# Two work items of each slot placed between three products instead of behind them, in a deformable-convolution kernel

### What does this kernel compute?

```python
def deform_conv(x, dy, dx, w, pad=1, dil=1):
    ...
    py = hh - pad + dil * ki + dy
    px = ww - pad + dil * kj + dx
    sampled = bilinear_sample(x, py, px)
    return jnp.einsum('nckhw,ock->nohw', sampled, w.reshape(w.shape[0], C, 9))

dy1, dx1 = build_offset(conv2d(x, w_tm1, b_tm1), conv2d(x, w_tr1, b_tr1))
out = deform_conv(x, dy1, dx1, w_dc1)
out = jax.nn.relu(group_norm(out, g1, be1, GROUPS))
dy2, dx2 = build_offset(conv2d(out, w_tm2, b_tm2), conv2d(out, w_tr2, b_tr2))
out = deform_conv(out, dy2, dx2, w_dc2)
out = group_norm(out, g2, be2, GROUPS)
return jax.nn.relu(out + residual)
```

### What was edited?

`accumulate` gets the slot's list of items and makes the first one behind the corner products and the second behind the cross products; the rest of the list is made behind all three as before. In slots 0 to 5 these two are the y items. In slot 6 the list begins with `px`, `py`, and in slot 7 with `px`, `yc`; the last pass has no items in slots 6 and 7. The order of the items among themselves stays.

```diff
-            def accumulate(t, r):
+            def accumulate(t, r, between):
...
                         last = nc.tensor.matmul(image[:, lo - ACC_BASE[k]:hi - ACC_BASE[k], a:z], weights, s,
                                                 start=False, stop=False)
+                    if g < 2:
+                        make(between[g:g + 1])
                 last.then_inc(s_used, 1)
...
-                    accumulate(t, r)
+                    accumulate(t, r, CHUNKS[t, r])
                     if r == ACC_LAST[k]:
                         zero_matmul(k, False).then_inc(acc_done, 1)
-                    make(CHUNKS[t, r])
+                    make(CHUNKS[t, r][2:])
```

### What does the profiler show before the change?

One profiled execution on the slowest core, in us unless ns is written; L12 is line 12 of the kernel. 1 busy time (PEld: TensorE's weight loads), 2 busy tenths in 40 slices (PEclk: granted clock), 3 DMA queues, 4 the chain that ended last, 5 costly groups with the idle time before them and its releaser, 6 DMA issues.

```text
span 541.5 us, 8813 instructions
## 1 busy us (share of the span) xinstructions
PE 454.5 (84%) x3036; PEld 193.0 (36%) x3046; DVE 345.9 (64%) x480; ACT 235.5 (43%) x455; POOL 48.8 (9%) x82
## 2 busy tenths in 40 slices
PE   0816869999999999998897869987999879987991
PEld 0410112222222222221222336555646454655771
DVE  6636958788778878880427674647566385647743
ACT  1400036677677767777432541074215612381211
POOL 4094400000000000120010130000010001000000
PEclk9985559999999999999999959999899889997997
DMA  7399900000000000000000000000000000000101
GB/s 283 78 207 221 192 11 2 1 2 1 1 0 1 0 1 0 1 2 1 1 0 2 0 1 1 1 1 1 1 2 1 1 1 1 1 2 2 40 1 43
DMA packets 8481, 15.04 MB, mean 28 GB/s; under 512 B 2763, under 2 KB 3083, under 8 KB 8446
## 3 DMA queue, kind: packets, MB, share of 16 engines
q10 hardware_dynamic: 3772, 7.32, 5.8%
q1 hardware_dynamic: 3762, 4.81, 3.4%
q0 software_dynamic: 912, 2.43, 2.0%
HBM read 10.23 MB, written 4.26 MB: 27 GB/s over the span
## 4 chain that ended last, share of the span: by engine, by line
PE 72%; DVE 10%; ACT 9%; DMA 5%; issue 4%; ACTq 0%; SPq 0%; DVEq 0%
PE ps L1251 14%; PE ps L1075 13%; PE ps L1175 11%; PE ps L1086 11%; PE ps L1067 9%; PE ps L1160 4%; DVE mx L723 3%; ACT arena L597 3%; DMA k_parts<-arena 3%; ACT arena L601 2%; PE ps L1048 2%; DVE arena L889 2%; ACT arena L571 2%; PE ps L1141 1%; PE ps L1183 1%
## 5 line engine op out<-in xcount | busy, mean ns | idle before, releaser
L723 DVE TENSOR_REDUCE mx<-ps 128x1 f32<-128x1024 f32 x128 | 152.8, 1222 | 46.5 <-PE ps L1067 45.3
L571 ACT ACTIVATE arena<-ps 128x512 f32<-128x512 f32 x256 | 139.1, 595 | 79.8 <-PE ps L1075 77.8
L1067 PE MATMUL ps<-arena 96*128 (+1 forms) x256 | 104.8, 428 | 16.2 <-DMA arena<-k_parts 12.5
L1075 PE MATMUL ps<-arena 98*128 (+1 forms) x256 | 98.5, 392 | 14.5 <-ACT arena L571 5.9
L1251 PE MATMUL ps<-arena 128*128 128x140 f32 (+9 forms) x576 | 85.8, 307 | 12.8 <-DVE arena L908 12.8
L1251 PEld LDWEIGHTS ps<-arena 128*128 128x128 f32 x576 | 74.0, 206 | 21.0 <-DVE arena L908 14.1
L587 ACT COPY arena<-ps 128x512 f32<-128x512 f32 x32 | 19.1, 596 | 137.7 <-PE ps L1175 137.7
L1175 PE MATMUL ps<-wdc_sb,flat 128*32 128x256 f32 x1024 | 67.5, 405 | 1.5 <-ACT arena L601 1.5
L1086 PE MATMUL ps<-arena 128*32 128x512 f32 x512 | 67.4, 604 | 0.0
L1075 PEld LDWEIGHTS ps<-arena 98*128 (+1 forms) x256 | 24.1, 97 | 118.0 <-ACT arena L571 59.8
L825 DVE COPY arena<-ps 128x512 f32<-128x512 f32 x32 | 22.1, 690 | 45.0 <-PE ps L1175 44.8
(11 more groups left out here) (121 smaller groups left out, 295.2 us busy)
## 6 DMA issues: line engine op xcount, KB each, us to landing
arena<-k_parts ACTq DMA_DIRECT2D x24, 128.0 KB, 6.5
arena<-q_parts SPq DMA_DIRECT2D x12, 128.0 KB, 4.3
k_parts<-arena ACTq DMA_DIRECT2D x6, 256.0 KB, 6.5
arena<-q_parts POOLq DMA_DIRECT2D x12, 128.0 KB, 6.4
wdc_sb<-in_w_dc ACTq DMA_DIRECT2D x1, 1024.0 KB
q_parts<-arena SPq DMA_DIRECT2D x3, 256.0 KB, 2.2
q_parts<-arena POOLq DMA_DIRECT2D x3, 256.0 KB, 5.9
coef_sb<-in_coef ACTq DMA_DIRECT2D x1, 578.2 KB, 8.5
```

What stands on the lines that cost most here:

```text
L571: nc.scalar.activation(probs[:, u % PBUF, :], ps[:, u % 2, :], ACT.Exp, scale=float(HD) ** -0.5).then_inc(probs_ready, 1)
L723: nc.vector.reduce_max(mx[:, i:i + 1], ps[:, buf:buf + 2, :], AX.XY).then_inc(max_taken, 1)
L1067: last = nc.tensor.matmul(ps[:, 2 + 2 * (i % 2) + keys, :], q_stack[0:STACK, head_cols(g, j, qt * 128, 128)], k_stack[0:STACK, head_cols(g ...
L1075: nc.tensor.matmul(ps[:, u % 2, :], k_stack[0:STACK + 2, head_cols(g, j, kt * 128, 128)], q_stack[0:STACK + 2, head_cols(g, j, half * HALF ...
```

### What were the times without the change?

| what | us |
|---|---|
| median of three runs | 549.14 (548.56 to 549.16) |
| the profiled execution's own time | 543.35 |
| span of its profile | 541.5 |
| TensorE products busy | 454.5 (84%) |
| TensorE weight loads busy | 193.0 (36%) |
| VectorE busy | 345.9 (64%) |
| ScalarE busy | 235.5 (43%) |
| accumulation products (line 1251), 576 of them | 85.8 |
| y products (line 1175), 1,024 of them | 67.5 |
| mean granted TensorE clock | 0.92 |

### Faster or slower?

Slower: a run takes 2.4% more time than it did.

The change made the kernel slower: 561.13 us in the median of four runs (558.8 to 564.84), against 548.85 us of the kernel before in four runs. The ratio is 1.0238, 95% interval 1.0176 to 1.030: 12.3 us more by the medians, and between 9.7 and 16.5 us by the interval. Medians in this text are of all runs, while each ratio leaves out slow runs, those more than 1.5% above the kernel's fastest, so it is not exactly the quotient of the medians.

A forecast was written before the change was run, and what follows sets the result against it. It took TensorE to set the pace in slots 0 to 5: 24 trips at 0.25 us add 6 us, perhaps 1 us sinks into waits, about 5 us more, giving 554.0 us, range 549.3 to 558.5 us.

The forecast's parts named there:

- the 24 additional trips: Slots with y items, six in four passes: each trip between full-width weights and 32-column tiles exposes 0.25 us, 6 us, bounds 0 to 18.
- TensorE sets the pace: Slots 0 to 5: TensorE's blocks follow without a gap, VectorE and ScalarE wait, so copying y earlier starts nothing TensorE waits for.
- The first step that failed: Slot 6 (1.35 and 1.17 us) and pass border (2.84 us): neither wait shrinks; perhaps 1 us of added time sinks in.
- The way to the other side: Slot 6: ScalarE starts sooner, saving 7.5 us over three passes; trips cost 3.6 us; 545.5 us. Faster by over 0.2%: 0.14.

### Why was the prediction wrong?

Its direction was right, its time was not: 554.0 us was forecast with at most 558.5, and 561.13 was measured, 12.3 us more than before in place of 5. The main cause of the loss is the one that it named, the 24 additional trips of TensorE from full-width weights to 32-column tiles and back: 7.6 us at the full clock. New waits and a longer stay at half clock, which it did not count, made the rest. Point by point:

That TensorE sets the pace, so that copying a y item earlier starts nothing, held. With both y items made in one block behind the corner products, the copies start earlier too, and the kernel took 544.63 us against 547.44; a slot takes 4.30 us there, as in before, so the 2.8 us are not a gain of these slots, and where they come from was not tested.

That the cost is the number of trips held. The same one-block kernel has as many trips as before and lost nothing, while with the y items split in all six slots, and nothing else changed, it took 554.48 us against 545.82. Nor does each break of the accumulation cost: with `px` and `yc`, both of full-width weights, between the products of the last slot of a pass, and no wait, that slot's products and items took 3.90 us, against 4.05 behind one another. The trip was forecast at 0.25 us, 6 us for 24, which was too little. Measured at the full clock, in the last pass of the kernel before and of the change, both with three throwaway products put in to keep the clock up, six split slots cost 34.99 - 33.09 = 1.90 us, 0.32 us each and 7.6 us for 24. In one slot of the change's trace, where the trip cost 0.27 us, half of it is the y items (2.00 us made one by one, 1.86 us as a block) and half the pieces of the accumulation (2.58 us in place of 2.45): at each return weight loads stand still for 0.41 us.

The Trainium skill, page "TensorEngine Tiling (Array Packing)", section "Key Properties", says that changing the tiling mode drains TensorE. The 0.41 us without a weight load behind every y item agree with it. Between `yc` and accumulation products, all of full width, the trace of the change in slots 6 and 7 alone shows no such pause.

The first step that failed is that the waits would stay as they are and swallow 1 us of the added time. The wait at the border of passes did stay, 2.84 us. But in slots 6 and 7 the change moves `px`, `py` and `yc` forward, and there TensorE found new waits: a `px` behind the corner products that waits 0.65 us for ScalarE to empty its bank held up cross and centre products, which in before go straight on behind the corner products. The change in these two slots alone took 550.35 us against 547.44 (ratio 1.0048, 0.9999 to 1.0098), and its trace shows 0.7 us more from slot 2 to the border in each of two passes and 0.1 us less in the third, 1.4 us in all. ScalarE's chain was rightly seen to run without a pause; what was missed is that the work standing behind a waiting instruction in TensorE's order waits with it.

The second is a term that the sum did not have: TensorE's clock. TensorE waits 2.8 to 3.4 us at a border of passes, and around it the granted clock falls to 1.2 GHz (0.50 of full from 377 to 383 us in the trace of before). Three slots behind a border take 13.55 us at the full clock; in the traces of before they took 15.2 to 16.8 us, and in those of the change 17.7 to 19.1 us, where 14.54 us are its own at the full clock. Less those, the half clock behind the last three borders cost 7.7 us before and 10.9 us in the change, as 48.31 - 3 x 13.55 and 54.49 - 3 x 14.54. With TensorE kept at work during these waits the change is 548.95 us against 539.39, 9.6 us apart in place of 12.3. By both, some 3 us of the cost are a longer stay at half clock; the second is a difference of two differences, so the size is loose.

The Trainium skill, page "TensorE: Matmul & The Clock Gate", section "What's actually happening", says that the slow clock is the default and that activity of TensorE releases it. The runs with work in the waits agree: the granted clock behind three borders was 1.00 there, against 0.80, 0.89 and 0.82.

Together: 7.6 us of trips, 1.4 us of new waits and 2.7 us of half clock, 11.7 of the 12.3 us, with the interval of the whole from 9.7 to 16.5 us. The forecast of 5 us is short by 1.6 us in the price of the trips, by 2.4 in the waits (1.4 new, 1 not swallowed) and by 2.7 in the clock, 6.7 of the 7.3 us that are missing. Open is why the split slots stay at half clock longer, and how the parts add up. The change in the first two slots of each pass alone showed the longer stay in one trace, yet took 548.36 us in ten runs from 540.86 to 550.84, against 547.44, so that it does not come with these slots alone in most executions. That kernel and the one with the next four slots changed (551.53 against 547.44 us) lost 5 us between them, the two together 8.7.

The way to the other side that the prediction named, ScalarE's chain starting sooner, did not occur: in slots 6 and 7 alone the passes became longer by 1.4 us, not shorter. It also counted too much to gain, 2.5 us of waits in each of three passes: the trace of before has 1.35 and 1.17 us in the pass that was read, and 1.35 and 0.17, 1.28 and 0.17 us in the two others.

### What carries over to other kernels?

Group TensorE's work by the shape of its weights: a block of products in 32-column tiles behind the first four of nine full-width products cost no more than behind all nine, but each further cut of it cost 0.32 us at the full clock here. Before an instruction is moved forward in an engine's queue, look at what it waits for and at what it will stand in front of. And a stretch behind a wait of TensorE is to be priced at the clock that the profile grants there, not at that of the steady slots.

### What did the runs show of the hardware?

Three products whose result is thrown away made the kernel before 6.4 us faster (539.39 against 545.82 us, ratio 0.9883, 0.9851 to 0.9916): set into the waits of TensorE at three pass borders, they kept the granted clock at 1.00 in the three slots behind each, where it had been 0.80, 0.89 and 0.82. More work on the busiest engine made the kernel faster.

The stay at half clock differs between executions of one kernel: the mean granted clock of the kernel before went from 0.906 to 0.923 over the 45 runs beside the experiments, and that of the kernel with slots 6 and 7 changed was 0.915 in three runs of 545.4 to 546.3 us and 0.907 to 0.910 in four of 550.4 to 552.6 us. A difference of 5 us between two single traces of this kernel can be that alone.
